# Scores and mask negated at their sources in a cross-attention kernel

**Trace summary.** One profiled execution on the slowest core, in us unless ns is written; L12 is line 12 of the kernel. 1 busy time (PEld: TensorE's weight loads), 2 busy tenths in 40 slices (PEclk: granted clock), 3 DMA queues, 4 the chain that ended last, 5 costly groups with the idle time before them and its releaser, 6 DMA issues.

```text
span 1844.6 us, 27801 instructions
## 1 busy us (share of the span) xinstructions
PE 1813.8 (98%) x9672; PEld 1652.0 (90%) x9672; DVE 1112.2 (60%) x2498; ACT 667.2 (36%) x1372; POOL 608.1 (33%) x427
## 2 busy tenths in 40 slices
PE   6999999999999999999999999999999999999998
PEld 5999999999888888889999998899999999999986
DVE  5631275566433333347666668877778777787755
ACT  4211210112322222231101114666666566565634
POOL 2224522126222222202222233444435344453514
PEclk9999999999999999999999999999999999999999
DMA  4112342235533333323222333332323333233223
GB/s 127 57 57 80 128 128 85 93 117 180 175 122 123 123 122 122 106 68 122 102 102 90 106 124 120 108 98 74 109 76 93 87 91 103 66 104 86 73 74 110
DMA packets 138531, 190.72 MB, mean 103 GB/s; under 512 B 42704, under 2 KB 109392, under 8 KB 137536
## 3 DMA queue, kind: packets, MB, share of 16 engines
q1 hardware_dynamic: 138432, 189.45, 33.2%
HBM read 142.49 MB, written 46.92 MB: 103 GB/s over the span
## 4 chain that ended last, share of the span: by engine, by line
PE 83%; DVE 2%; POOL 1%; issue 1%; DMA 1%; ACT 1%; SPq 0%; DVEq 0%; ACTq 0%; POOLq 0%
PE bank L195 76%; PE bank L1854 4%; PE bank L101 1%; PE bank L2124 1%; PE bank L181 1%; PE bank L2137 1%; DVE e_scores L1607 1%; POOL shared_operand_low L314 1%; DMA aw_weights_then_ctx_rows<-in_wk 0%; DVE e_scores L1587 0%; POOL w_rest_low L756 0%; PE bank L1249 0%; PE bank L1246 0%; PE bank L2107 0%; DVE e_p_t_low L1794 0%
## 5 line engine op out<-in xcount | busy, mean ns | idle before, releaser
L195 PE MATMUL bank<-shared_operand_high,w_first_high 128*128 128x448 f32 (+1 forms) x768 | 280.5, 365 | 5.4 <-POOL w_first_low L486 2.7
L195 PE MATMUL bank<-shared_operand_high,w_first_low 128*128 128x448 f32 (+1 forms) x768 | 279.7, 364 | 0.0
L195 PE MATMUL bank<-shared_operand_low,w_first_high 128*128 128x448 f32 (+1 forms) x768 | 279.6, 364 | 0.0
L1598 ACT ACTIVATE e_scores<-e_scores,e_nmax 112x375 f32<-112x375 f32 x256 | 155.6, 615 | 122.0 <-DVE e_nmax L1591 116.5
L314 POOL TENSOR_TENSOR shared_operand_low<-ctx_raw,shared_operand_high 128x768 fp32r<-128x768 f32 x64 | 119.2, 1875 | 198.4 <-ACT shared_operand_high L310 198.4
L195 PEld LDWEIGHTS bank<-shared_operand_high,w_first_high 128*128 128x128 f32 x768 | 145.3, 189 | 17.9 <-POOL w_first_low L486 3.0
L195 PEld LDWEIGHTS bank<-shared_operand_high,w_first_low 128*128 128x128 f32 x768 | 145.2, 189 | 11.9
L195 PEld LDWEIGHTS bank<-shared_operand_low,w_first_high 128*128 128x128 f32 x768 | 145.3, 189 | 11.7
L1388 POOL TENSOR_TENSOR w_first_low<-aw_weights_then_ctx_rows,w_first_high 128x1024 fp32r<-128x1024 f32 x30 | 71.9, 2396 | 224.1 <-ACT w_first_high L1370 224.1
L1587 DVE CUSTOM_DVE_ANT_0 e_scores<-bank,e_mask_then_layer_ffn 112x375 f32<-112x375 f32 x256 | 139.8, 546 | 9.6 <-PE bank L195 0.4
L1568 POOL TENSOR_TENSOR e_v_low<-e_raw_v,e_v_high 128x384 fp32r<-128x384 f32 x64 | 65.2, 1019 | 228.4 <-ACT e_v_high L1557 228.4
(11 more groups left out here) (249 smaller groups left out, 4465.5 us busy)
## 6 DMA issues: line engine op xcount, KB each, us to landing
ctx_raw<-in_ctx_t SPq DMA_DIRECT2D x64, 384.0 KB, 3.9
e_raw_wo<-in_wo SPq DMA_DIRECT2D x32, 512.0 KB, 4.8
aw_weights_then_ctx_rows<-in_wq SPq DMA_DIRECT2D x30, 512.0 KB, 3.6
q_rotated<-q_rotated_then_x_rows SPq DMA_DIRECT2D x64, 224.0 KB, 1.9
e_raw_q<-q_rotated SPq DMA_DIRECT2D x64, 224.0 KB, 2.8
v_rows<-v_out SPq DMA_DIRECT2D x48, 256.0 KB, 2.4
e_raw_v<-v_rows SPq DMA_DIRECT2D x64, 192.0 KB, 3.4
k_rotated<-k_rotated_sb SPq DMA_DIRECT2D x64, 188.0 KB, 1.9
```

What stands on the lines that cost most here:

```text
L195: mm = pe.matmul(out, stationary[a], moving[b], start=(first and i == 0), stop=(last and i == 2))
L1598: act.activation(self.s_buf[:, t, h, 0:KEYS], self.s_buf[:, t, h, 0:KEYS], ACT.Exp, bias=self.nm[:, t, h:h + 1], accum_out=self.total[:, t ...
```

**Starting point.**

| | before |
|---|---|
| median of 3 runs | 1845.01 us (1844.8 to 1845.16) |
| the profiled execution's own time | 1846.37 us |
| its span, first to last instruction | 1844.6 us |
| TensorE busy | 1813.8 us (98%) |
| VectorE busy | 1112.2 us (60%) |
| ScalarE busy | 667.2 us (36%) |
| GpSimd busy | 608.1 us (33%) |
| mean granted clock of TensorE | 0.998 of full speed |
| chain that ended last, by engine | PE 83%, DVE 2%, POOL 1%, ACT 1% |

**Computes.**

```python
q = (query @ wq).reshape(bs, sq, HQ, DK).transpose(0, 2, 1, 3)
k = (key @ wk).reshape(bs, sk, HKV, DK)
v = (value @ wv).reshape(bs, sk, HKV, DV)
...
q = apply_rope(q, pos)
k = apply_rope(k, curr_seq_pos + jnp.arange(sk))
scores = jnp.einsum('bhqd,bhkd->bhqk', q, k) / scale
attn = jax.nn.softmax(scores + m[:, None, :, :], axis=-1)
out = jnp.einsum('bhqk,bhkd->bhqd', attn, v)
```

**Modification.** The rotation table of the queries is made with the negative scale, so that the scores come out negated. ScalarE negates the whole mask once, between two of its weight roundings ahead of the attention. The masked sum is then the negated masked score, its minimum is the negated maximum, and the exponential is taken with scale -1.0 and that minimum as bias. The operation that negated the maximum (one for each of the 4 heads of a step, 256 in all) is gone, and ScalarE waits for the masked sum directly.

```diff
-LOWEST = -3.4028234663852886e38
+HIGHEST = 3.4028234663852886e38
...
         weight_high(LAST - 1, 0, 4 * LAST - 2)
+        first.negate_mask(act)
         first.split_high(act)
...
             dve.tensor_tensor_reduce(self.s_buf[:, t, h, 0:KEYS], self.s_bank[h % 2][0:SEQ, 0:KEYS], self.mask[:, u, :],
-                                     1.0, LOWEST, ALU.add, ALU.max,
-                                     self.mx[:, t, h:h + 1]).then_inc(self.masked, 1)
-            dve.wait_ge(self.masked, 4 * s + h + 1)
-            dve.tensor_scalar(self.nm[:, t, h:h + 1], self.mx[:, t, h:h + 1], -1.0, None,
-                              ALU.mult).then_inc(self.negated, 1)
+                                     1.0, HIGHEST, ALU.add, ALU.min,
+                                     self.least[:, t, h:h + 1]).then_inc(self.masked, 1)
...
         for h in heads:
-            act.wait_ge(self.negated, 4 * s + h + 1)
-            act.activation(self.s_buf[:, t, h, 0:KEYS], self.s_buf[:, t, h, 0:KEYS], ACT.Exp, bias=self.nm[:, t, h:h + 1],
+            act.wait_ge(self.masked, 4 * s + h + 1)
+            act.activation(self.s_buf[:, t, h, 0:KEYS], self.s_buf[:, t, h, 0:KEYS], ACT.Exp,
+                           bias=self.least[:, t, h:h + 1], scale=-1.0,
                            accum_out=self.total[:, t, h:h + 1]).then_inc(self.exped, 1)
...
+    def negate_mask(self, act):
+        act.wait_ge(self.mask_in, 16)
+        act.activation(self.mask_region[0:SEQ, :], self.mask_region[0:SEQ, :], ACT.Copy,
+                       scale=-1.0).then_inc(self.mask_negated, 1)
+
     def take_mask(self, dve):
         dve.memset(self.s_buf[:, :, :, KEYS:KEYS_PAD], 0.0).then_inc(self.padded, 1)
-        dve.wait_ge(self.mask_in, 16)
+        dve.wait_ge(self.mask_negated, 1)
...
-        rope_q=rope_tables(SEQ, float(P) ** -0.5), rope_k=rope_tables(KEYS_EVEN, 1.0),
+        rope_q=rope_tables(SEQ, -float(P) ** -0.5), rope_k=rope_tables(KEYS_EVEN, 1.0),
```

More of the change, by code:

```diff
@@ L1509, in __init__ @@
         self.s_buf = sb("e_scores", [SEQ, 2, H, KEYS_PAD])
-        self.mx, self.nm = sb("e_max", [SEQ, 2, H]), sb("e_nmax", [SEQ, 2, H])
+        self.least = sb("e_least", [SEQ, 2, H])
         self.total, self.inv = sb("e_total", [SEQ, 2, H]), sb("e_inv", [SEQ, 2, H])
@@ L1523, in __init__ @@
         self.scored, self.masked = sem("e_scored"), sem("e_masked")
-        self.negated, self.exped = sem("e_negated"), sem("e_exped")
+        self.mask_negated, self.exped = sem("e_mask_negated"), sem("e_exped")
         self.inverted, self.normed = sem("e_inverted"), sem("e_normed")
```

**Forecast.** TensorE was taken to bound nearly all of the attention, VectorE its first five steps. 1845.0 less 3.3 us (five steps) and 1.7 us (clock) gave 1840.0 us; predicted 1840.2 us, range 1838.8 to 1842.6.

**After the run.** About level: a run takes 0.23% less time than it did.

The kernel after takes 1841.20 us in the median of 20 runs (1835.67 to 1846.02), the kernel before 1845.08 us in the same session (1842.49 to 1848.18). The ratio is 0.9977 with a 95% interval of 0.9970 to 0.9984, so the change saves between 3.0 and 5.5 us. The profiled execution has a span of 1841.0 us, against 1844.6 before. VectorE's busy time fell from 1112.2 to 1060.2 us: 52.0 us of its busy time are gone, and some 4 us of the kernel's.

A forecast was written before the change was run, and what follows sets the result against it.

The forecast's parts named there:

- The place of the gain: First five attention steps, where query-head rotations load VectorE: sum 3.3 us; nothing from 1240 to 1765 us, where TensorE is the bound.
- 0.17 us for each head, 0.7 us a step: VectorE in the first five attention steps: each removed negation, seen to cost 0.15 to 0.19 us, gives 0.17 us.
- TensorE's 9.96 us caps the gain at 0.64 us each: The three attention steps of 10.60 us: TensorE's own 9.96 us limits each step's gain to 0.64 us.
- The first and the fifth give 0.7 us each: First and fifth attention step: each gains the full 0.7 us of its removed negations.
- the strongest way to no gain: Fifth step: VectorE's normalising operations (3.02 us) stretch further beside GpSimd, the clock still drops: 1843.3 us, 1845.5 with late high parts.
- 1.70 us of idleness, after which the clock drops, 1.7 us: End of the fifth step: with TensorE's idleness cut to 1.0 us, the granted clock no longer falls to 0.85, saving 1.7 us.
- stalls of some 0.6 us: The other four of the first five steps: their stalls of this size bring no such clock drop.
- ScalarE's negation of the mask costs nothing: Ahead of the attention: some 3 us, before 5.62 us of idleness; high parts come 3 us later, needed only 10 us later.

**Why the prediction was right, and which of its steps were not.**

The prediction said 1840.2 us (1838.8 to 1842.6), faster by over 0.2%; measured were 1841.20 us beside 1845.08 us and a ratio of 0.9977 with an interval of 0.9970 to 0.9984, so a gain of over 0.2% is likely but not certain. The place of the gain was right. Its two largest terms, three steps at their cap and the clock, were not what they were taken for, and part of the agreement is luck.

**The cause.** The change saves time in the first five steps of the attention, where VectorE is the bound, and nowhere else that these runs can tell. With the negations put back in those five steps alone, 20 of 256, the kernel took 1846.20 us beside 1845.65 us of before (ratio 1.0003, 0.9994 to 1.0013), and its first six steps (from the first transposes of one to those of the next) 64.69 us against 61.71 us after. With the 232 from the sixth step on put back instead, the six steps stayed at 61.59 us and the ratio at 0.9984. In the long stretch behind them (1240 to 1760 us) TensorE is busy 520.00 of 520.00 us and VectorE 365.00 us (408.18 before), and a step takes the same 9.9 to 10.0 us. At equal clock the traces give 64.65 - 61.71 = 2.94 us for the first six steps, 0.16% of the time; the 64.65 us are those of a second execution of the kernel before, in which the clock didn't fall. The gain so read is at the lower edge of the measured gain of 3.0 to 5.5 us; the kernel with the 232 put back, whose first five steps are those of after, had a ratio of 0.9984, just this.

**"0.17 us for each head, 0.7 us a step", what a removed negation was to give: too small.** The start of the next masked sum followed the last by 0.77 us and now does by 0.47 us: 0.30 us, not 0.17. The negation started 0.19 us ahead of the next sum, but 0.11 us from the reading of the last sum's accumulator to the negation stood ahead of that and fell away too. Counting from the first masked sum to the low part (1144.85 to 1146.28 us before, 1146.03 to 1146.96 us after) and from the third to the reciprocal (1147.87 to 1150.16 us, 1148.56 to 1150.47 us), a step's chain on VectorE loses 0.50 + 0.38 = 0.88 us, not 0.7.

**"TensorE's 9.96 us caps the gain at 0.64 us each" in the three steps of 10.60 us, the second to the fourth: failed.** The cap is real, but they didn't reach it. They took 10.42, 10.40 and 10.39 us, a gain of 0.2 us each. Against the step's first transposes VectorE arrives 0.24 us earlier at the addition that ends the queries' rotation, while GpSimd's low part of the keys, which waits for ScalarE, which waits for TensorE, comes 0.46 us later. The addition now overlaps the low part of the keys and takes 1.31 us, not 0.63 us: 0.88 saved, 0.68 given back. With the low parts of queries and keys cut to two columns in these steps the addition took 0.62 us, the steps 9.96, 9.90 and 9.95 us, and the kernel 1840.11 us beside 1845.51 us of before. Both operations read two tensors in SBUF. The Trainium skill's page "SBUF — State Buffer", section "Who interferes with whom", states that a VectorE instruction with two SBUF inputs contends with a GpSimd instruction that reads SBUF; the 1.31 us beside 0.63 us agree with it.

**"The first and the fifth give 0.7 us each": right for the first, mis-sized for the fifth.** The first gave 0.58 us. The fifth gave 1.79 us (12.00 to 10.21). Its four normalising operations went from 3.02 to 2.14 us, because they are done before GpSimd's low part of the queries begins. In the kernel before, with that low part and the keys' behind it cut to two columns, they took 2.15 us and the step 11.12 us: 0.88 us of the stall were this overlap. Those four operations have one tensor in SBUF as input and one as output. The same section of the Trainium skill's page "SBUF — State Buffer" states that a `tensor_scalar` can contend with GpSimd as well, if its operands allow a mode that also takes the pair of SBUF ports shared with GpSimd. The 3.02 beside 2.15 us agree with it. The rest of the 1.79 us, 0.91, is the shorter chain: the first of the four starts 8.01 us into the step, where it was 8.92. Put back in the fifth step alone, four negations cost 1.67 us. The prediction had seen the 3.02 us and used them for the strongest way to no gain; they worked the other way. (The time given for the worst case there, 1845.5 us, adds up to 1845.3.)

**"1.70 us of idleness, after which the clock drops, 1.7 us", as a gain of every execution: failed.** In the trace of before the matmuls behind the idleness stood 0.37 us apart, not 0.20 us (the lower of the clock's two levels, 1.2 GHz and not 2.4), and the sixth step took 11.55 us. But another execution of the same kernel had the same 12.00 us and 1.71 us idle, and then 10.04 us at a clock of 1.00; so had the two kernels with the negations back in the fifth step (12.00 and 11.90 us, 1.68 and 1.70 us idle, then 10.03 and 10.04 us). The drop, worth 1.51 us, was in one trace of four. It is part of the difference between the two first traces, 66.16 - 61.71 = 4.45 us, and no steady part of the gain. Whether it comes often enough in the timed runs to make up what the measured 3.9 us have over 2.94 us stays open: the interval holds both. The mean granted clock of the timed runs doesn't tell: 0.9979 in 31 runs of before and 0.9983 in 20 of after, but 0.9974 in ten with the negations back from the sixth step on, where the trace has no such idleness. The prediction also set the 1.70 us against "stalls of some 0.6 us" in the other steps; that is their time above 9.96 us, and TensorE's idleness ahead of the transposes was 0.26 to 0.30 us there. With the negations gone the transposes don't wait at all, so what an idleness of 1.0 us would do was not tested; one of 0.83 us, in the kernel with the shortened low parts, was followed by a clock of 1.00.

**The sum.** Predicted were 3.3 + 1.7 = 5.0 us (0.15 x 11.70 is 1.76). Measured, the terms of the five steps are 0.58 + 0.17 + 0.19 + 0.20 + 1.79 = 2.93 us, and the clock's 1.5 us in some executions. That the sum of five steps came near 3.3 us is luck: three steps gave under a third of what was forecast, and the fifth two and a half times.

**"ScalarE's negation of the mask costs nothing": right.** It took 2.70 us, between two weight roundings, and the kernel's work stood the same 1.31 us behind that of the other trace ahead of it and behind it. ScalarE's idle time before the next rounding shrank from 5.62 to 4.09 us, by 1.5 us, where the prediction had what follows 3 us later; a wait of 0.96 us for a DMA fell away among the high parts between.

**What to carry to other kernels.**

Look for the few steps in which the thinned engine is the bound, and count there: 20 of 256 removed operations made the gain. When an engine gets faster, look at what the engine beside it will be doing at the new times: the same saving lost 0.68 us to an overlap with GpSimd in each of three steps and won 0.88 us from a vanished one in another. A drop of TensorE's clock that stands in one trace isn't yet a cost of the kernel; take a second trace before it goes into a sum.

**What the runs showed of the hardware.**

- An operation of VectorE from SBUF to SBUF takes longer beside a subtraction of GpSimd on SBUF, and sometimes the subtraction does too. The addition of two 128x448 tensors took 0.62 us alone and 1.31 us beside a subtraction, which kept its 1.00 us. Four scalings of 112x375 took 1.39 us beside none (in the long stretch of the kernel after), 2.15 us beside one and 3.02 us beside two; there GpSimd's subtraction of 128x448 took 1.35 us, and 1.15 us else. A product of VectorE with one input in PSUM took its 0.61 us beside such a subtraction as well.
- The negation of one column took 0.15 us busy but held the next masked sum up by 0.30 us.
- After 1.7 us of TensorE's idleness the granted clock fell in one trace of four, for some ten matmuls, 0.37 us apart, and stayed at 1.00 in three.
